# Expert rows transposed by VectorE in 32 by 32 blocks, and expert weights copied two tiles ahead

### Which function is being tuned?

```python
# x: 4 x 1024 tokens of 128; E = 8 experts, K = 2 chosen for each token, hidden size H = 512
scores = jnp.einsum('bsd,de->bse', x, Wr) + br
_, topk_idx = jax.lax.top_k(scores, K)
indicator = jax.nn.one_hot(topk_idx, E, dtype=scores.dtype).sum(-2)
weights = jax.nn.softmax(jnp.where(indicator > 0, scores, neg_inf), axis=-1)
for i in range(E):
    xi = x * indicator[..., i:i + 1]
    h = jax.nn.relu(jnp.einsum('bsd,dh->bsh', xi, W1[i]) + b1[i])
    yi = jnp.einsum('bsh,hd->bsd', h, W2[i]) + b2[i]
    out = out + yi * weights[..., i:i + 1]
...
x = x + 0.5 * _L0_ffn_ref(_layernorm(x), ...)
x = x + _L0_attn_ref(_layernorm(x), ...)
x = x + 0.5 * _L0_ffn_ref(_layernorm(x), ...)
```

### What does the change do?

The row load is cut into four quarters of 32 columns, each landing on 32 partitions so that rows lie in 32 by 32 blocks, and a fifth small load for the two tag columns. VectorE transposes the blocks from `xs` to `xst` itself; TensorE's `turn` and its waits are gone, and so is the copy out of PSUM bank 4. `wbuf` has three buffers in place of two, and ScalarE copies weights two tiles ahead.

```diff
--- before.py
+++ after.py
@@ -48,6 +48,10 @@
 WSTEP = B2_AT + 4
 EPS_LN = 1e-5
 XSLOTS = 4
+Q = 32
+QUARTERS = D // Q
+LANDED = 16 * (QUARTERS + 1)
+WSLOTS = 3
 YSLOTS = 12
 YOWN = 8
 XD = D + 2
@@ -525,9 +529,10 @@
         fill_at = sb("fill_at", [P, E], I32)
 
 
-        xs = sb("xs", [P, XSLOTS, SUB, XD])
+        xs = sb("xs", [P, XSLOTS, ST // Q, Q])
+        tags = sb("tags", [P, XSLOTS, SUB, XD - D])
         xst = carve([P, 2, ST])
-        wbuf = carve([P, 2, WSTEP])
+        wbuf = carve([P, WSLOTS, WSTEP])
         hid = carve([P, 2, HC, ST])
         yt = carve([P, 2, ST])
         more = carve([P, (YSLOTS - YOWN) * SUB, D])
@@ -629,7 +634,6 @@
         xs_in = [sem(f"xs_in{k}") for k in range(XSLOTS)]
         y_out = [sem(f"y_out{k}") for k in range(YSLOTS)]
         y_in = [[sem(f"y_in{f}{c}") for c in range(len(PARTS[f]))] for f in range(2)]
-        xs_turned = sem("xs_turned")
         xst_full = sem("xst_full")
         w_full = sem("w_full")
         h_full = sem("h_full")
@@ -733,7 +737,13 @@
                     if N >= XSLOTS:
                         sp.wait_ge(xst_full, N - XSLOTS + 1)
                     at = sp.value_load(r_at[0:1, n:n + 1], min_val=0, max_val=ROWS - ST)
-                    sp.dma_start(xs[:, N % XSLOTS, :, :], part(xs_dram, at)).then_inc(xs_in[N % XSLOTS], 16)
+                    for a in range(QUARTERS):
+                        sp.dma_start(xs[Q * a:Q * (a + 1), N % XSLOTS, :, :],
+                                     xs_dram[bass.ds(at, ST), Q * a:Q * (a + 1)].rearrange("(b t) d -> t b d", t=Q))\
+                            .then_inc(xs_in[N % XSLOTS], 16)
+                    sp.dma_start(tags[:, N % XSLOTS, :, :],
+                                 xs_dram[bass.ds(at, ST), D:XD].rearrange("(j p) d -> p j d", p=P))\
+                        .then_inc(xs_in[N % XSLOTS], 16)
 
                 def fetch(c):
 
@@ -1077,11 +1087,18 @@
 
                 def turned(n):
                     N = f * NST + n
-                    dve.wait_ge(xs_turned, N + 1)
-                    dve.scalar_tensor_tensor(out=y_at[:, n, :], in0=xs[:, N % XSLOTS, :, D + 1],
-                                             scalar=code[:, n:n + 1], in1=xs[:, N % XSLOTS, :, D],
+                    dve.wait_ge(xs_in[N % XSLOTS], LANDED * (N // XSLOTS + 1))
+                    dve.scalar_tensor_tensor(out=y_at[:, n, :], in0=tags[:, N % XSLOTS, :, 1],
+                                             scalar=code[:, n:n + 1], in1=tags[:, N % XSLOTS, :, 0],
                                              op0=ALU.not_equal, op1=ALU.add)
-                    dve.tensor_copy(xst[:, N % 2, :], bank[4][:, 0:ST]).then_inc(xst_full, 1)
+                    if N >= 2:
+
+                        dve.wait_ge(h_full, HC * (N - 1))
+                    if f and n == 0 and pl is FAST:
+
+                        dve.wait_ge(pv_done, BT * NB - 2)
+                    dve.transpose(xst[:, N % 2, :].rearrange("p (b t) -> p b t", t=Q), xs[:, N % XSLOTS, :, :])\
+                        .then_inc(xst_full, 1)
 
                 def rows(n):
                     N = f * NST + n
@@ -1433,9 +1450,9 @@
                         if n == G.first and G.pieces:
                             act.wait_ge(planned, G.plan)
                     at = act.value_load(w_at[0:1, n:n + 1], min_val=0, max_val=(E - 1) * WSTEP)
-                    if N >= 2:
-                        act.wait_ge(yt_full, N - 1)
-                    act.activation(wbuf[:, N % 2, 0:WUSED], weights[f][:, bass.ds(at, WUSED)], ACT.Copy)\
+                    if N >= WSLOTS:
+                        act.wait_ge(yt_full, N - WSLOTS + 1)
+                    act.activation(wbuf[:, N % WSLOTS, 0:WUSED], weights[f][:, bass.ds(at, WUSED)], ACT.Copy)\
                         .then_inc(w_full, 1)
 
                 act.wait_ge(bias_in, f + 1)
@@ -1443,17 +1460,21 @@
 
                     act.wait_ge(pv_done, BT * NB - 2)
                 fetch(0)
+                if f == 0:
+                    fetch(1)
                 for n in range(NST):
                     N = f * NST + n
                     for c in range(HC):
                         act.wait_ge(h_full, N * HC + c + 1)
                         act.activation(hid[:, N % 2, c, :], bank[c][:, 0:ST], ACT.Relu,
-                                       bias=wbuf[:, N % 2, B1_AT + c:B1_AT + c + 1]).then_inc(relu_done, 1)
-                    if n + 1 < NST:
+                                       bias=wbuf[:, N % WSLOTS, B1_AT + c:B1_AT + c + 1]).then_inc(relu_done, 1)
+                    if f and n < 2:
                         fetch(n + 1)
+                    if (f == 0 or n) and n + 2 < NST:
+                        fetch(n + 2)
                     act.wait_ge(y_full, N + 1)
                     act.activation(yt[:, N % 2, :], bank[6][:, 0:ST], ACT.Identity,
-                                   bias=wbuf[:, N % 2, B2_AT:B2_AT + 1]).then_inc(yt_full, 1)
+                                   bias=wbuf[:, N % WSLOTS, B2_AT:B2_AT + 1]).then_inc(yt_full, 1)
                     if (f, n) in GATES:
                         gate(PHASES[GATES[f, n]])
 
@@ -1528,15 +1549,6 @@
 
         @block.tensor
         def _(pe):
-            def turn(f, n):
-                N = f * NST + n
-                pe.wait_ge(xs_in[N % XSLOTS], 16 * (N // XSLOTS + 1))
-                if N:
-                    pe.wait_ge(xst_full, N)
-                for j in range(SUB):
-                    mm = pe.transpose(bank[4][:, j * P:(j + 1) * P], xs[:, N % XSLOTS, j, 0:D], ident[:, :])
-                mm.then_inc(xs_turned, 1)
-
             def back(f, n):
                 N = f * NST + n
                 pe.wait_ge(yt_full, N + 1)
@@ -1551,19 +1563,15 @@
             def experts(f, pl):
 
                 closing = pl.blocks[NB + 1] if f and pl is FAST else []
-                if not closing:
-                    turn(f, 0)
                 for n in range(NST):
                     N = f * NST + n
-                    if n + 1 < NST and (f, n + 1) not in LATER:
-                        turn(f, n + 1)
                     pe.wait_ge(xst_full, N + 1)
                     pe.wait_ge(w_full, N + 1)
                     if n == 0 and closing:
 
                         pe.wait_ge(exp_done, 2 * BT * NB)
                     for c in range(HC):
-                        pe.matmul(bank[c][:, 0:ST], wbuf[:, N % 2, c * P:(c + 1) * P], xst[:, N % 2, :],
+                        pe.matmul(bank[c][:, 0:ST], wbuf[:, N % WSLOTS, c * P:(c + 1) * P], xst[:, N % 2, :],
                                   start=True, stop=True).then_inc(h_full, 1)
                     if n:
                         back(f, n - 1)
@@ -1571,8 +1579,6 @@
                         pe.wait_ge(bias_in, 1)
                     elif pl is GENERAL:
                         pe.wait_ge(attended, 1)
-                    if (f, n + 1) in LATER:
-                        turn(f, n + 1)
                     if n == 0:
                         fills(pl, closing, 0)
                     elif n == 1:
@@ -1584,7 +1590,7 @@
                         fills(PREFIX, PREFIX.blocks[n], 0)
                     for c in range(HC):
                         pe.wait_ge(relu_done, N * HC + c + 1)
-                        mm = pe.matmul(bank[6][:, 0:ST], wbuf[:, N % 2, W2_AT + c * D:W2_AT + (c + 1) * D],
+                        mm = pe.matmul(bank[6][:, 0:ST], wbuf[:, N % WSLOTS, W2_AT + c * D:W2_AT + (c + 1) * D],
                                        hid[:, N % 2, c, :], start=(c == 0), stop=(c == HC - 1))
                     mm.then_inc(y_full, 1)
                     if n == 0:
@@ -1762,9 +1768,6 @@
                         fills(pl, pl.blocks[K + 1], c)
                     if K == NB - 1:
                         values(K, BT - 2)
-
-                        pe.wait_ge(exp_done, 2 * BT * NB - 2)
-                        turn(1, 0)
                         values(K, BT - 1)
 
             pe.wait_ge(consts, 4)
```

### What does the profiler show before the change?

How to read it: one execution, slowest core, us unless ns; L and a number is a source line. 1 busy time by engine, 2 the same in 40 slices (tenths; PEclk the granted TensorE clock), 3 DMA queues, 4 the chain that set the end, 5 groups by cost and what they waited for, 6 DMA issues and landing times.

```text
span 876.8 us, 16527 instructions
## 1 busy us (share of the span) xinstructions
PE 785.3 (90%) x5457; PEld 418.7 (48%) x5457; DVE 464.6 (53%) x1748; ACT 750.5 (86%) x1028; POOL 336.2 (38%) x403
## 2 busy tenths in 40 slices
PE   4499999999889998999888999999889899999993
PEld 3378888888312222222222222322213278888882
DVE  7865522578756576226555464335532556622455
ACT  3348888876889999999999999999999977888882
POOL 2767777756501120102100002100472354777543
PEclk9999999999999999999999999999999999999997
DMA  7723433421110000000000000015011022432543
GB/s 235 167 80 87 126 102 84 127 59 59 49 49 2 1 1 2 1 1 1 1 1 2 1 1 1 1 38 155 29 53 44 22 64 59 127 100 86 161 134 94
DMA packets 65100, 52.79 MB, mean 60 GB/s; under 512 B 7847, under 2 KB 58840, under 8 KB 65009
## 3 DMA queue, kind: packets, MB, share of 16 engines
q1 hardware_dynamic: 55920, 34.73, 14.9%
q0 software_dynamic: 9088, 16.94, 5.9%
HBM read 29.56 MB, written 23.90 MB: 61 GB/s over the span
## 4 chain that ended last, share of the span: by engine, by line
PE 47%; ACT 28%; issue 13%; DVE 6%; POOL 4%; DMA 2%; ACTq 0%; SPq 0%; POOLq 0%; DVEq 0%
ACT arena L1479 27%; PE psum L1566 13%; PE psum L1587 12%; PE psum L1700 7%; PE psum L1686 3%; PE psum L1612 3%; PE psum L1659 2%; PE psum L1537 2%; POOL sorted_x L824 2%; PE psum L1547 2%; POOL chosen_y L832 1%; PE psum L1623 1%; PE psum L1654 1%; DVE prod L1369 1%; DMA sorted_x<-XN,dest 0%
## 5 line engine op out<-in xcount | busy, mean ns | idle before, releaser
L1479 ACT ACTIVATE arena<-psum 128x1024 f32<-128x1024 f32 x512 | 473.1, 1141 | 8.0 <-PE psum L1686 7.6
L1700 PE MATMUL psum<-arena,V 128*16 128x512 f32 x2048 | 270.2, 599 | 2.2 <-DVE oT L1126 2.1
L824 POOL DMA_INDIRECT sorted_x<-XN,dest x128 | 125.0, 977 | 145.3 <-DVE dest L993 108.1
L1450 ACT ACTIVATE arena<-psum,arena 128x256 f32<-128x256 f32 x312 | 138.1, 473 | 26.5 <-PE psum L1566 25.5
L1566 PE MATMUL psum<-arena 128*128 128x256 f32 x624 | 149.8, 384 | 0.4 <-ACT arena L1438 0.4
L1587 PE MATMUL psum<-arena 128*128 128x256 f32 x624 | 147.9, 380 | 0.0
L1686 PE MATMUL psum<-weights 32*128 32x512 f16 x1024 | 101.3, 385 | 45.5 <-ACT arena L1479 42.1
L832 POOL DMA_INDIRECT chosen_y<-own,y_at x108 | 105.9, 980 | 57.8 <-DVE own L1091 29.9
L1566 PEld LDWEIGHTS psum<-arena 128*128 128x128 f32 x624 | 113.7, 192 | 14.6 <-issue 1.7
L1587 PEld LDWEIGHTS psum<-arena 128*128 128x128 f32 x624 | 113.0, 190 | 13.1
L1686 PEld LDWEIGHTS psum<-weights 32*128 32x128 f16 x1024 | 26.0, 91 | 186.4 <-ACT arena L1479 166.9
(11 more groups left out here) (179 smaller groups left out, 760.0 us busy)
## 6 DMA issues: line engine op xcount, KB each, us to landing
xs<-sorted_x SPq DMA_DIRECT2D x78, 130.0 KB
weights<-in_L_ffn_W_dram SPq DMA_DIRECT2D x2, 2048.0 KB, 9.2
weights<-in_L_ffn_W_dram SPq DMA_DIRECT2D x16, 256.0 KB, 6.7
weights<-chosen_y SPq DMA_DIRECT2D x4, 1024.0 KB, 5.8
sorted_x<-zeros SPq DMA_DIRECT2D x23, 130.0 KB, 6.2
X<-in_L_attn_x_dram SPq DMA_DIRECT2D x8, 256.0 KB, 4.6
sorted_x<-XN,dest POOLq DMA_INDIRECT x128, 2.4
weights<-chosen_y SPq DMA_DIRECT2D x1, 2048.0 KB, 8.8
```

The costliest lines, as they stand in the source:

```text
L824: pool.indirect_dma_start(xs_dram, bass.IndirectOffsetOnAxis(ap=dest[:, k, i:i + 1], axis=0), XN[:, i, :], None).then_inc(scattered[G.g], 16)
L1450: act.activation(hid[:, N % 2, c, :], bank[c][:, 0:ST], ACT.Relu, bias=wbuf[:, N % 2, B1_AT + c:B1_AT + c + 1]).then_inc(relu_done, 1)
L1479: act.activation(probs[:, u % PSLOTS, :], psum[:, at:at + 2, :].rearrange("p b n -> p (b n)"), ACT.Exp, scale=UNSCALE).then_inc(exp_done, 1)
L1700: mm = pe.matmul(bank[6][32 * j:32 * j + VW, :], V[:, b % 2, c, 4 * g + j, :], probs[:, u % PSLOTS, j % 2 * 512:(j % 2 + 1) * 512], start= ...
```

### How long did it take before?

| what | before |
|---|---|
| time, median of 3 runs | 877.95 us (876.77 to 877.99) |
| the profiled execution | 878.69 us, span 876.8 us |
| TensorE busy | 785.3 us (90%) |
| ScalarE busy | 750.5 us (86%) |
| VectorE busy | 464.6 us (53%) |
| GpSimd busy | 336.2 us (38%) |
| DMA packets, bytes | 65100, 52.79 MB |

### What happened to the run time?

Change in run time: +0.72%.

| what | after |
|---|---|
| time, median of 4 runs | 883.80 us (882.64 to 884.22) |
| before, the same chips, median of 4 runs | 877.36 us (875.86 to 877.99) |
| ratio after to before | 1.0072, 95% interval 1.0056 to 1.0088 |
| span of the profiled execution | 882.0 us (before 876.8) |
| TensorE busy | 772.8 us (before 785.3) |

The account below looks back on a forecast made before the run. TensorE was taken to bound the two stages of 39 expert tiles. 78 tiles by 0.22 us are 17 us, less 4 us for late loads and stage joins: 13 us faster, 865 us, 8 in 10 between 857 and 895.

Parts of the forecast that it names:

- The bound and the gain per tile: Both stages of 39 expert tiles: TensorE bounds; without transposes of arriving rows, 3.68 us a tile in place of 3.90.
- 17 us: Both expert stages: gain counted as 78 tiles by 0.22 us, before 4 us were taken off.
- the price of five DMAs in place of one: Early first stage: five DMAs make an already awaited row load later; 4 us off for that and the stage joins.
- The danger: Row load: 80 packets per DMA engine a tile at 37 ns, 3.0 us; 3.5 of 3.68 us with result rows.
- packets of 50 ns: Row loads of both stages need 4.5 us a tile, DMA sets the pace, about 915 us; any slower end 0.22.
- such a loss: Early first stage: what TensorE gained ahead of a late row load is lost waiting; within the 4 us taken off.

### Why was the prediction wrong?

**The bound and the gain per tile were right.** It said that TensorE sets the pace of the expert tiles and that without its transposes of the arriving rows a tile takes 3.68 us in place of 3.90. The trace after shows 3.68 us. Away from the five places where it lost time the kernel gained 15.2 us, about 13 us of it at this pace, where 17 us were counted over all 78 tiles.

**The step that failed is the price of five DMAs in place of one.** The prediction said that five DMAs make a load later at a point early in the first stage, and took off 4 us for that and for the joins of the stages. The loss was 21.0 us, at five places over both stages. It did not price what issuing a DMA takes of the sync engine's queue. One tile's load now holds that queue for 3.16 us: four issues 0.50 us apart, one of 0.39 us and an address read. TensorE uses a tile in 3.68 us, so the queue that was far ahead before has 0.5 us a tile left. Wherever something else stands in it (stores of blank rows, a group of rows that comes late, a bulk fetch of result rows), it falls behind and is still behind tiles later. This is the main cause of the slower time: with the five issues cut to two and the small packets kept, the kernel took 868.4 us (0.9887 of before); with the five issues kept and large packets, it took 882.5 us (1.0052), like the change itself with 883.8 us (1.0072). So 15.4 us hang on the issues. The Trainium skill, page "Perfetto Trace Analysis", section "Optimizing DMA Performance", names this case: a kernel can be bound on the sequencer that issues its DMAs, whose track is then solid DMA slices, and that time is not data movement. The trace agrees in the main: issues and address reads follow one another at 3.16 us a tile, 2.2 us of it issues, while the 16 DMA engines were busy for a share of 0.48 in the second stage.

**The danger was looked for in the wrong place.** The prediction took 80 packets for each DMA engine and tile at up to 37 ns, 3.0 us, and named packets of 50 ns as the way to a slower end, at 915 us. Small packets cost next to nothing: with two issues a tile the kernel took 868.0 us with 256 packets of 512 bytes a tile and 868.4 us with 1024 of 128 bytes. From the queue's shares in these two kernels, the rows' packets (64 of the 80) took about 0.8 us a tile of each engine (an estimate: 16.0% of 868.1 us on 16 engines against 19.1% of 866.8 us is 427 us for 59904 more packets, and 19968 packets at the 28.8 ns mean of the first kernel are 575 us; together 1002 us over 78 tiles and 16 engines). The Trainium skill's page "DMA: Bandwidth & Descriptors", section "Specifications", gives 512 bytes as the least size for line rate, with a read-modify-write below. Here the 128-byte packets cost 0.4 us of the kernel's time with two issues a tile and 1.3 us with five, the size of the spread between runs.

**What was left out besides: who shares the queue and who stands behind whom.** The longest wait of TensorE in the changed kernel, 5.7 us, began with a bulk fetch that went out 9 us later than before, behind late loads. VectorE waited for it, and the row transposes stood behind that wait in VectorE's program. With that fetch put two tiles earlier in the queue and nothing else changed, that wait was gone (0.9 us one tile earlier was left), the expert tiles of the second stage took 148.6 us in place of 155.3 in the profiled executions, and the kernel took 880.1 us in the median (1.0024 of before, against 1.0072).

**Fewer issues alone did not bring the whole gain.** With two issues and large packets 868.0 us were measured, not the 860 us that 17 us would give. In the first stage VectorE then waits 6.6 us for result rows that GpSimd sends, and these come no earlier (their fetch went out at 159.55 us, before at 159.40). At that point TensorE falls from 5.5 us ahead of the kernel before to 1.4 us behind it, and with two issues and small packets from 5.3 to 1.1 us ahead. So most of the gain that stays is from the second stage, 153.3 us before, 145.1 and 145.2 us in these two kernels. The prediction had named such a loss, but only for a late load early in the first stage.

### What carries over to other kernels?

Count the issues on each DMA queue as work on an engine: issues a tile, times what one holds the queue, plus address reads, against the time of a tile. A queue that is faster than the tile by a little only looks free: with 3.16 us in 3.68, it wins back only 0.5 us a tile, and TensorE paid for interruptions of a few microseconds at five places. When work moves from a busy engine to an in-order engine that looks idle, see what that engine waits for next, because the moved work now waits behind it.

### What did the runs show that was not expected?

An issue of 1024 packets of 128 bytes, one of 256 packets of 512 bytes and one of 256 packets of 520 bytes hold the sync queue equally long, 0.37 to 0.38 us; 256 packets of 128 bytes on 32 partitions hold it 0.32 us (medians of 78 or more issues). With its register moves, a tile's load of rows held the queue 0.57 us as one DMA and 1.99 us cut into four, with the same 1024 packets (first loads of the two stretches shown above).

The wait that a late load makes is not all that it costs. After 5.72 us without work the granted clock was 0.50 (the lower of its two levels, 1.2 and 2.4 GHz) from 836 to 840 us and four products took 3.78 us in place of 1.89; after 0.88 us of waiting in another run they took 1.99 us. After a wait of 2.71 us (tile 13 of the first stage) they also took 1.99 us, though another of 2.75 us, one tile earlier, was followed by 3.60 us: the length of the wait alone does not tell which.
